# Cross-attention with a Mamba block between: the product with the values moved between the two halves of the scores

## The chip, the cores and the metric

The kernel runs on one core of a Trainium2 chip. The metric is the device time of one execution in microseconds (us), the median of several. TensorE does the matrix products, VectorE (DVE) the row maxima and the divisions, ScalarE (ACT) the exponentials, GpSimd (POOL) converts masks and splits numbers into parts, SyncE (SP) issues the transfers.

## What is computed

Sixteen batch elements go through two layers one after the other. Layer 0 is masked cross-attention with 16 heads of 16 channels (512 queries, 1601 keys), an output projection, a residual and a layer norm. Layer 1 is a Mamba-2 block and then a second cross-attention with 8 heads of 32 channels over the same context:

```
scores = einsum('bhqd,bhkd->bhqk', Q, K) / sqrt(HD)
scores = where(mask == 0, -1e9, scores)
ctx    = einsum('bhqk,bhkd->bhqd', softmax(scores), V)
```

Everything is float32; products of higher accuracy are built from bfloat16 or fp32r parts that are stacked along the contraction.

## The kernel before

A hardware loop runs over the 16 batch elements. In one pass the heads are worked off in six groups of four (`GH = 4`): groups `gi` 0 to 3 are layer 0 (`G0 = 4`), then comes the Mamba block and the raw scores of layer 1, then groups 4 and 5 are layer 1. I number them first to sixth in the text. Each group walks over `KT = 13` tiles of 128 keys.

For one key tile TensorE computes the transposed scores (keys on partitions, 512 queries on columns) of the four heads, in two halves of two heads (`scores`, L899). In layer 0 a head is two matmuls, L910 with the keys and L912 that adds the mask; in layer 1 it is one, L914. The halves have two PSUM banks each: banks 0 and 1, and 2 and 3. ScalarE turns each half into exponentials with one instruction of 128x1024 elements (L1281) that goes to the SBUF tile `PR[:, t % 2]`. Then TensorE multiplies the exponentials with the values (`times_v`, L920, matmuls of L939) and accumulates in bank 6; in layer 1 a second set of matmuls with ones (L944) accumulates the sums in bank 7. `times_v` of tile `t - 1` is issued behind both halves of the scores of tile `t`.

Engines follow their own instruction streams in program order and meet at semaphores:

- `s_s` counts halves of scores done; each exponential waits for its half.
- `s_p` counts exponentials done. A half waits for the exponential of the same half of the tile before (L905), since that one read its banks. `times_v` waits for both exponentials of its tile (L931).
- `s_pv` counts tiles multiplied; the exponentials of tile `t` wait until the product of tile `t - 2` has released its half of `PR` (L1278).
- After the last tile ScalarE copies bank 6 to `ctxn` (L1286). In groups 1 to 3 `spread_sums` (L951) of the group before then multiplies that copy, and VectorE divides (`divide`, L1502: a reciprocal and a product).

Beside this work runs a second stream: the row maxima of the raw scores of layer 0. An entry is one TensorE matmul (L876, into bank 4 or 5 in turn) and one VectorE reduction over it (L1468); an entry needs the reduction of the entry before the last. A planner written as the table `CUTS` (L395) spreads 260 entries over the tiles of the groups. Each tile has six slots, and `between(t, slot)` issues what the table puts there. In the kernel before, slots 0 to 3 stand behind the four heads of the tile's scores and slots 4 and 5 behind the product with the values. The first, second, third, fifth and sixth group carry about 4 to 5 entries a tile, but the third has none from tile 10 on and the sixth two a tile before tile 4; the fourth group has none at all. VectorE walks through the same table, with the division in front of slot 4 of tile 0.

The first group also projects the values of layer 0, one tile at a time, between the scores and `times_v` (L990, matmuls of L857). The sixth group stops in tile 4 for `back()` (L963), five key projections of the next batch element, which wait for transfers and for ScalarE and GpSimd.

The lines that matter most:

```python
if n >= 2:
    pe.wait_ge(s_p, b * 2 * NG * KT + n - 1)                    # L905, a half of scores
pe.wait_ge(s_p, b * 2 * NG * KT + (gi * KT + t + 1) * 2)        # L931, the product
act.wait_ge(s_s, b * 2 * NG * KT + (gi * KT + t) * 2 + half + 1)  # L1280, an exponential
```

Of the kernel before, what the change touches and what calls it, by code (L numbers as in the profile page):

```python
# [26 lines left out]
P = 128  # L27
H0, HD0 = 16, 16
H1, HD1 = 8, 32
GH = 4  # L30
G0, G1 = H0 // GH, H1 // GH
NG = G0 + G1
# [9 lines left out]
SROWS = KROWS + NPART  # L42
# [3 lines left out]
SROWS1 = RROWS1 + NPART1  # L46
# [4 lines left out]
def xattn_mamba(nc, x, xt, ctxt, mask, maskt, mask1, wq0, bq0, wk0, bk0, wv0, bv0, wo0, bo0, ln_g, ln_b,  # L51
# [6 lines left out]
    KT = -(-S // P)  # L58
# [27 lines left out]
    with ExitStack() as ctx:  # L86
# [29 lines left out]
        identb = sb("identb", [P, P], BF16)  # L116
# [56 lines left out]
        def at_offset(name, shape, dt, off):  # L173
            return nc.alloc_sbuf_tensor_at(name, shape, dt, offset=off)

        KS = [at_offset(f"KS{i}", [P, GH, SP], BF16, (k_first, k_slots, k_slots + kslot, k_slots + 2 * kslot)[i])
              for i in range(G0)]
        QS = [at_offset(f"QS{i}", [P, GH, T], BF16, (q_first, q_slots, q_slots + qslot, q_slots + 2 * qslot)[i])
              for i in range(G0)]
        KS1 = [at_offset(f"KS1_{g}", [P, GH, SP], F32R, k_slots + 2 * g * kslot) for g in range(G1)]  # L180
        QS1 = [at_offset(f"QS1_{g}", [P, GH, T], F32R, q_slots + 2 * g * qslot) for g in range(G1)]
# [9 lines left out]
        maskk = at("maskk", [P, KT, T], BF16)  # L191
# [36 lines left out]
        ps = ctx.enter_context(nc.psum_tensor("ps", [P, 8, 512], F32))  # L228
# [39 lines left out]
        s_s = sem("s_s")  # L268
        s_p = sem("s_p")
# [556 lines left out]
        def _(pe):  # L826
# [69 lines left out]
                                   KS1[g][0:RROWS1, h, cc[e]:cc[e] + CW], start=True, stop=True)  # L896
                mm.then_inc(s_r1, 1)

            def scores(b, gi, t, between):  # L899

                for half in range(2):
                    n = (gi * KT + t) * 2 + half

                    if n >= 2:
                        pe.wait_ge(s_p, b * 2 * NG * KT + n - 1)  # L905
                    for e in range(2):
                        h = 2 * half + e
                        o = ps[:, 2 * half + e, :]
                        if gi < G0:
                            pe.matmul(o, KS[gi][0:SROWS, h, t * P:(t + 1) * P], QS[gi][0:SROWS, h, :],  # L910
                                      start=True, stop=False)
                            mm = pe.matmul(o, identb[:, :], maskk[:, t, :], start=False, stop=True)  # L912
                        else:
                            mm = pe.matmul(o, KS1[gi - G0][0:SROWS1, h, t * P:(t + 1) * P], QS1[gi - G0][0:SROWS1, h, :],  # L914
                                           start=True, stop=True)
                        if e == 1:
                            mm.then_inc(s_s, 1)
                        between(t, h)

            def times_v(b, gi, t, between):  # L920
                if t == 0:

                    if gi == G0:
                        pe.wait_ge(s_vfree, (b + 1) * KT)
                    else:
                        pe.wait_ge(s_ctxn, LEAD + b * NG + gi)
                    if gi > G0:
                        pe.wait_ge(s_scopy, b * G1 + gi - G0)
                if gi == 0:
                    pe.wait_ge(s_projfree, b * KT + t + 1)  # L930
                pe.wait_ge(s_p, b * 2 * NG * KT + (gi * KT + t + 1) * 2)  # L931
                for j in range(GH):
                    if gi < G0:
                        h = gi * GH + j
                        l = v0[:, t, h * VW:h * VW + 32]
                    else:
                        h = (gi - G0) * GH + j
                        l = v1[:, t, h * HD1:(h + 1) * HD1]
                    mm = pe.matmul(ps[32 * j:32 * j + 32, 6, :], l, PR[:, t % 2, j, :],  # L939
                                   start=(t == 0), stop=(t == KT - 1), tile_position=(0, 32 * j))  # L940
                if gi >= G0:
                    between(t + 1, 4)
                    for j in range(GH):
                        mm = pe.matmul(ps[32 * j:32 * j + 32, 7, :], ones[:, 0:32], PR[:, t % 2, j, :],  # L944
                                       start=(t == 0), stop=(t == KT - 1), tile_position=(0, 32 * j))
                mm.then_inc(s_pv, 1)
                if gi < G0:
                    between(t + 1, 4)
                between(t + 1, 5)

            def spread_sums(b, g):  # L951

# [6 lines left out]
            def group(b, gi):  # L959
                pos = gi - G0 if gi >= G0 else gi + G1  # L960
                be = b + 1 if gi >= G0 else b

                def back():  # L963
                    for j, item in enumerate(BACK):
                        if j == 0:
                            pe.wait_ge(s_rawfree, LEAD + be * NENT + FIRST1)
                        project(be, item, 4 + (FIRST1 + j) % 2, BACK[j - 2] if j >= 2 else None)

                def between(t, slot):
                    if pos == 1 and (t, slot) == (BACK_STEP, 0):  # L970
                        back()
                    for e in beside[pos].get((t, slot), ()):
                        if pos == 1 and e in (FIRST1, FIRST1 + 1):
                            pe.wait_ge(s_rest, rests(be, BACK[e - FIRST1 + 2]) + 1)
                        entry(be, e)

                if gi < G0:
                    pe.wait_ge(s_mload[gi], LEAD + (b + 1) * 16)
                    pe.wait_ge(s_stack[gi], LEAD + (b + 1) * STACK)
                    pe.wait_ge(s_slot, b * G0 + gi + 1)  # L980
                else:
                    pe.wait_ge(s_mload1[gi - G0], LEAD + (b + 1) * 16 * NPART1)
                for t in range(KT + 1):
                    if t < KT:
                        scores(b, gi, t, between)
                    if t == 0 and 0 < gi < G0:
                        spread_sums(b, gi - 1)
                    if gi == 0 and t < KT:
                        project(b, V0[t], 7, V0[t - 1] if t else None)
                    if t >= 1:  # L990
                        times_v(b, gi, t - 1, between)
                    else:
                        between(0, 4)
                        between(0, 5)

            def window_sums(b, c):

# [389 lines left out]
        def _(dve):  # L1387
# [127 lines left out]
            def group(b, gi):  # L1515
                pos = gi - G0 if gi >= G0 else gi + G1
                be = b + 1 if gi >= G0 else b
                for t in range(KT + 1):
                    for slot in range(SLOTS):
                        if t == 0 and slot == GH and gi not in (0, G0):  # L1520
                            divide(b, gi - 1)
                        if gi == 0 and slot == GH and t < KT:
                            take_v0(b, t)
                        for e in beside[pos].get((t, slot), ()):
                            entry(be, e)
# [6 lines left out]
            with dve.Fori(0, B) as b:  # L1532
# [4 lines left out]
                for i in range(QT):  # L1537
                    n = b * QT + i + 1
# [197 lines left out]
```

## Time and profile before

| what | value |
|---|---|
| time, median of 3 runs | 9346.83 us (9342.91 to 9347.22) |
| the profiled execution: its time / its span | 9338.74 us / 9336.7 us |
| TensorE (PE) busy | 7945.1 us, 85% |
| VectorE busy | 5175.2 us, 55% |
| ScalarE busy | 3325.7 us, 36% |
| mean granted TensorE clock | 0.88 of full |

The profile is one execution. Busy times are shares of the span; PE is matmuls and PEld the weight loads beside them. A row of the timeline says when an instruction started, how long it took, and in square brackets how long its engine had been idle and what ended that. Matmuls overlap: the length of one holds its way through the array, so the distance between the starts of two is what one costs, and idle time of TensorE is partly hidden in these lengths. Lines joined as x2 or x8 are several instructions of one kind in a row.

### The profile page before, as it was taken

How to read it: one execution, taken by the hardware profiler on the slowest of the kernel's cores; microseconds unless marked ns; L12 is line 12 of the kernel's file. 1: busy time of each engine (PE TensorE's matmuls, PEld its weight loads, DVE VectorE, ACT ScalarE, POOL GpSimd, SP SyncE). 2: the span in 40 equal slices, each digit the busy share in tenths (PEclk: the TensorE clock that was granted, in tenths of full speed). 3: DMA queues.
4: the chain of work that ended last, by engine and by line, in shares of the span. 5: the costliest groups of instructions: out<-in, count | busy, mean ns of one | idle time of the engine just before them, and what ended most of it. 6: DMA issues, size and time to landing. Idle time of an engine off the chain costs nothing.

```text
span 9336.7 us, 126518 instructions
## 1 busy us (share of the span) xinstructions
PE 7945.1 (85%) x36866; PEld 3514.3 (38%) x36866; DVE 5175.2 (55%) x12793; ACT 3325.7 (36%) x4038; POOL 1900.6 (20%) x1759
## 2 busy tenths in 40 slices
PE   4988888897888979889888898888889888897888
PEld 1343433334333343433434334343343433334343
DVE  4566465565655556455563656646556565555645
ACT  1424334242342424324243342433424234242432
POOL 3030220402113031130302203022040211303113
PEclk6989889898997979989798898988989899897998
DMA  4131331413204042131322313133141320404213
GB/s 81 20 68 31 46 56 20 70 28 57 52 12 77 21 65 44 22 70 24 68 35 41 60 20 66 32 46 55 20 70 28 57 52 12 77 21 65 44 21 70
DMA packets 217075, 425.44 MB, mean 46 GB/s; under 512 B 35797, under 2 KB 126839, under 8 KB 216067
## 3 DMA queue, kind: packets, MB, share of 16 engines
q1 hardware_dynamic: 216399, 417.03, 26.5%
q8 instruction: 351, 5.75, 0.3%
q14 instruction: 325, 2.66, 0.1%
HBM read 194.50 MB, written 8.51 MB: 22 GB/s over the span
## 4 chain that ended last, share of the span: by engine, by line
PE 54%; issue 15%; DVE 13%; DMA 8%; POOL 5%; SPq 3%; ACT 1%; DVEq 0%; POOLq 0%; ACTq 0%
PE ps L939 13%; PE ps L876 10%; PE ps L910 7%; PE ps L912 7%; DMA stage<-in_mask 5%; DVE mx L1497 5%; PE ps L944 4%; PE ps L857 3%; PE ps L914 3%; DVE rs L1510 2%; PE ps L895 2%; DMA KS<-const_krows 1%; PE ps L1054 1%; DVE xc L1609 1%; PE ps L1204 1%
## 5 line engine op out<-in xcount | busy, mean ns | idle before, releaser
L1281 ACT ACTIVATE PR<-ps 128x1024 f32<-128x1024 f32 x2496 | 2501.3, 1023 | 3177.1 <-PE ps L912 1691.1
L1468 DVE CUSTOM_DVE_ANT_0 ps<-ps,maskq 128x402 f32<-128x402 f32 x4201 | 2412.5, 587 | 1685.4 <-PE ps L876 1544.5
L876 PE MATMUL ps<-KS,QS 96*128 96x402 bf16 x4201 | 1464.1, 357 | 360.2 <-DVE mx L1468 261.7
L939 PE MATMUL ps<-PR,vbuf 128*32 128x512 f32 x9984 | 1376.9, 624 | 5.1 <-ACT PR L1281 5.1
L910 PE MATMUL ps<-QS,KS 99*128 99x512 bf16 x3328 | 1286.7, 387 | 15.1 <-DVE xres L1693 14.9
L912 PE MATMUL ps<-maskk,identb 128*128 128x512 bf16 x3328 | 1281.9, 385 | 0.0
L876 PEld LDWEIGHTS ps<-KS,QS 96*128 96x128 bf16 x4201 | 402.7, 99 | 1984.8 <-DVE mx L1468 1301.4
L1497 DVE TENSOR_REDUCE mx<-ps 128x2 f32<-128x804 f32 x1024 | 930.6, 987 | 305.7 <-PE ps L895 305.6
L895 PE MATMUL ps<-KS,QS 97*128 97x402 f32 x2048 | 818.6, 543 | 181.6 <-DMA QS<-const_krows 96.6
L670 POOL TENSOR_TENSOR khl<-rest,khl 128x402 fp32r<-128x402 f32 (+1 forms) x128 | 123.2, 962 | 3392.3 <-ACT rest L1247 3392.3
L914 PE MATMUL ps<-QS,KS 99*128 99x512 f32 x1664 | 757.6, 530 | 20.7 <-DVE small L1494 10.9
L895 PEld LDWEIGHTS ps<-KS,QS 97*128 97x128 f32 x2048 | 465.0, 273 | 525.5 <-DVE mx L1497 402.3
L1510 DVE RECIPROCAL rs<-ps 128x512 f32<-128x512 f32 x64 | 214.9, 3358 | 743.1 <-PE ps L957 743.1
L1468 DVE DVE_READ_ACCUMULATOR2_ANT mx<- 128x1 f32 x4201 | 594.1, 141 | 0.0
L857 PE MATMUL ps<-ctxs,wk_s 128*128 128x402 f32 (+1 forms) x1056 | 454.1, 563 | 101.0 <-ACT rest L1247 66.0
L654 POOL TENSOR_SCALAR maskq<-stage 128x402 bf16<-128x402 int32 (+1 forms) x272 | 425.8, 1565 | 520.1 <-DMA stage<-in_mask 509.1
L910 PEld LDWEIGHTS ps<-QS,KS 99*128 99x128 bf16 x3328 | 328.0, 99 | 491.6 <-ACT PR L1281 178.2
L654 POOL TENSOR_SCALAR maskk<-stage 128x512 bf16<-128x512 int32 (+1 forms) x238 | 428.2, 1799 | 236.2 <-DMA stage<-in_maskt 228.5
L944 PE MATMUL ps<-PR,ones 128*32 128x512 f32 x3328 | 458.8, 625 | 0.0
L857 PE MATMUL ps<-wv_s,ctxs 128*128 128x256 f32 (+1 forms) x1664 | 435.2, 399 | 8.2 <-ACT rest L1247 8.2
L912 PEld LDWEIGHTS ps<-maskk,identb 128*128 128x128 bf16 x3328 | 331.2, 100 | 282.1 <-issue 15.4
L914 PEld LDWEIGHTS ps<-QS,KS 99*128 99x128 f32 x1664 | 336.6, 210 | 159.3 <-issue 96.1
(179 smaller groups left out, 6970.9 us busy)
## 6 DMA issues: line engine op xcount, KB each, us to landing
KS<-khl SPq DMA_DIRECT2D x402, 200.1 KB
KS<-khl SPq DMA_DIRECT2D x96, 800.5 KB
stage<-in_maskt SPq DMA_DIRECT2D x204, 256.0 KB
stage<-in_mask SPq DMA_DIRECT2D x204, 201.0 KB
ctxs<-in_ctxt SPq DMA_DIRECT2D x17, 1601.0 KB, 16.8
QS<-qhl SPq DMA_DIRECT2D x402, 64.0 KB
QS<-q1hl SPq DMA_DIRECT2D x96, 256.0 KB
win_s<-in_w_in SPq DMA_DIRECT2D x16, 1288.0 KB, 5.7
```

The costliest lines, as they stand in the source:

```text
L654: nc.gpsimd.tensor_scalar(dst, stage[0:rows, n % 2, 0:w], 0.0, MASKED, ALU.is_equal, ALU.mult)\
L857: mm = pe.matmul(o, l, r, start=(k == 0), stop=(k == DT - 1))
L876: pe.matmul(ps[:, bank, 0:w], QS[gi][0:KROWS, h, i * P:(i + 1) * P], KS[gi][0:KROWS, h, c0:c0 + w], start=True, stop=True).then_inc(s_raw, 1)
L895: mm = pe.matmul(ps[:, bank + e, 0:CW], QS1[g][0:RROWS1, h, i * P:(i + 1) * P], KS1[g][0:RROWS1, h, cc[e]:cc[e] + CW], start=True, stop=True)
L910: pe.matmul(o, KS[gi][0:SROWS, h, t * P:(t + 1) * P], QS[gi][0:SROWS, h, :], start=True, stop=False)
L912: mm = pe.matmul(o, identb[:, :], maskk[:, t, :], start=False, stop=True)
L914: mm = pe.matmul(o, KS1[gi - G0][0:SROWS1, h, t * P:(t + 1) * P], QS1[gi - G0][0:SROWS1, h, :], start=True, stop=True)
L939: mm = pe.matmul(ps[32 * j:32 * j + 32, 6, :], l, PR[:, t % 2, j, :], start=(t == 0), stop=(t == KT - 1), tile_position=(0, 32 * j))
L944: mm = pe.matmul(ps[32 * j:32 * j + 32, 7, :], ones[:, 0:32], PR[:, t % 2, j, :], start=(t == 0), stop=(t == KT - 1), tile_position=(0, 32 ...
L1281: nc.scalar.activation(PR[:, t % 2, 2 * half:2 * half + 2, :], ps[:, 2 * half:2 * half + 2, :], ACT.Exp, scale=scale).then_inc(s_p, 1)
L1468: nc.vector.tensor_tensor_reduce(src, src, maskq[:, i, c0:c0 + w], 1.0, -3.0e38, ALU.add, ALU.max, mx[:, c, h * QT + i:h * QT + i + 1]).th ...
L1497: nc.vector.tensor_reduce(mx[:, 2 * c:2 * c + 2, h * QT + i], ps[:, bank:bank + 2, 0:CW], AX.X, ALU.max)\
```

## The change

In each tile `scores` is called twice, for one half each, and what stood behind both halves now stands between them. Before, a tile was: first half, second half, (value projection,) product of tile `t - 1`. Now it is: first half, (value projection or `spread_sums`,) product of tile `t - 1`, second half. The last product of a group stands alone in a fourteenth step in both kernels. The slots are renumbered in the order of the stream: 0 and 1 behind the heads of the first half, 2 and 3 behind the product, 4 and 5 behind the heads of the second half. In layer 1 slot 2 stands between the product and the sums with ones. `CUTS` is unchanged. On VectorE the division and the addition of the value bias stand in front of slot 2 instead of slot 4. Nothing else changes: not the waits' conditions, not the number of instructions, not any other engine's stream.

```diff
-            def scores(b, gi, t, between):
-                for half in range(2):
-                    n = (gi * KT + t) * 2 + half
+            def scores(b, gi, t, half, between):
+                n = (gi * KT + t) * 2 + half
...
-                        between(t, h)
+                    between(t, 4 * half + e)
...
                 if gi >= G0:
-                    between(t + 1, 4)
+                    between(t + 1, 2)
...
                 if gi < G0:
-                    between(t + 1, 4)
-                between(t + 1, 5)
+                    between(t + 1, 2)
+                between(t + 1, 3)
...
                 for t in range(KT + 1):
                     if t < KT:
-                        scores(b, gi, t, between)
+                        scores(b, gi, t, 0, between)
                     if t == 0 and 0 < gi < G0:
                         spread_sums(b, gi - 1)
                     if gi == 0 and t < KT:
                         project(b, V0[t], 7, V0[t - 1] if t else None)
                     if t >= 1:
                         times_v(b, gi, t - 1, between)
                     else:
-                        between(0, 4)
-                        between(0, 5)
+                        between(0, 2)
+                        between(0, 3)
+                    if t < KT:
+                        scores(b, gi, t, 1, between)
...
-                        if t == 0 and slot == GH and gi not in (0, G0):
+                        if t == 0 and slot == 2 and gi not in (0, G0):
                             divide(b, gi - 1)
-                        if gi == 0 and slot == GH and t < KT:
+                        if gi == 0 and slot == 2 and t < KT:
                             take_v0(b, t)
```

## Rows read from the trace of the kernel before

**Rows 1.** The page, part 1: busy time, share of span, instructions of each engine
```profile
PE 7945.1 (85%) x36866; PEld 3514.3 (38%) x36866; DVE 5175.2 (55%) x12793; ACT 3325.7 (36%) x4038; POOL 1900.6 (20%) x1759
```

**Rows 2.** Stretches of one batch: length, busy of each engine, PEclk, DMA, GB/s
```profile
3058.00:3120.00 62.00, 59.43 (x319) 25.52 (x319) 41.75 (x134) 26.61 (x26) 2.79 (x4) 1.00 0.23 39
3128.00:3131.40 3.40, 3.29 (x14) 0.99 (x14) 1.87 (x7) 0.70 (x1) 0.00 (x0) 0.52 0.00 0
3225.80:3263.80 38.00, 37.84 (x214) 11.64 (x210) 4.05 (x2) 25.79 (x27) 0.00 (x0) 1.00 0.00 1
3400.00:3487.00 87.00, 68.08 (x162) 37.62 (x162) 61.42 (x74) 9.12 (x16) 40.58 (x35) 0.68 0.52 99
3510.00:3545.00 35.00, 34.72 (x220) 10.81 (x212) 21.37 (x70) 15.67 (x16) 10.70 (x7) 1.00 0.13 35
```

**Rows 3.** Groups by line, whole span: busy us, mean ns, idle before, releasers
```profile
L939 PE MATMUL ps<-PR,vbuf 128*32 128x512 f32 x9984 | 1376.9, 624 | 5.1 <-ACT PR L1281 5.1
L910 PE MATMUL ps<-QS,KS 99*128 99x512 bf16 x3328 | 1286.7, 387 | 15.1 <-DVE xres L1693 14.9 <-issue 0.2
...
L914 PE MATMUL ps<-QS,KS 99*128 99x512 f32 x1664 | 757.6, 530 | 20.7 <-DVE small L1494 10.9 <-ACT PR L1281 9.8
...
L910 PEld LDWEIGHTS ps<-QS,KS 99*128 99x128 bf16 x3328 | 328.0, 99 | 491.6 <-ACT PR L1281 178.2 <-issue 74.9
```

**Rows 4.** Timeline, TensorE, fourth group: start, length, engine, line, operation, count
```profile
3253.03 1.06 PE L939 MATMUL ps<-PR,vbuf 128*32 128x512 f32 x8
3254.03 0.39 PE L910 MATMUL ps<-QS,KS 99*128 99x512 bf16 x1
...
3254.48 0.38 PE L910 MATMUL ps<-QS,KS 99*128 99x512 bf16 x1
...
3255.35 0.38 PE L910 MATMUL ps<-QS,KS 99*128 99x512 bf16 x1
...
3255.88 1.07 PE L939 MATMUL ps<-PR,vbuf 128*32 128x512 f32 x8
```

**Rows 5.** Timeline, an exponential that stands alone and the product before it
```profile
3173.55 0.38 PE L912 MATMUL ps<-maskk,identb 128*128 128x512 bf16 x1
...
3173.97 1.02 ACT L1281 ACTIVATE PR<-ps 128x1024 f32<-128x1024 f32 x1 [0.52 <-PE ps L912]
```

**Rows 6.** Timeline, all engines, from the third group's last tile into the fourth
```profile
3222.83 1.94 ACT L1281 ACTIVATE PR<-ps 128x1024 f32<-128x1024 f32 x2 [0.91 <-PE ps L912]
...
3223.59 1.07 PE L939 MATMUL ps<-PR,vbuf 128*32 128x512 f32 x8
...
3224.82 1.07 PE L939 MATMUL ps<-PR,vbuf 128*32 128x512 f32 x8 [0.16 <-ACT PR L1281]
...
3225.82 0.39 PE L910 MATMUL ps<-QS,KS 99*128 99x512 bf16 x1
...
3225.95 0.60 ACT L1286 ACTIVATE ctxn<-ps 128x512 f32<-128x512 f32 x1 [1.19 <-PE ps L939]
```

**Rows 7.** Timeline, TensorE, a second-group tile with raw scores between
```profile
3168.70 0.38 PE L910 MATMUL ps<-QS,KS 99*128 99x512 bf16 x1
...
3170.44 1.07 PE L939 MATMUL ps<-PR,vbuf 128*32 128x512 f32 x8
```

**Rows 8.** Timeline, TensorE, first group: the value projection
```profile
3103.07 1.03 PE L857 MATMUL ps<-wv_s,ctxs 128*128 128x256 f32 x4
```

**Rows 9.** Timeline, TensorE, a layer-1 tile of the fifth group
```profile
3531.14 0.77 PE L914 MATMUL ps<-QS,KS 99*128 99x512 f32 x2
...
3532.32 0.54 PE L914 MATMUL ps<-QS,KS 99*128 99x512 f32 x1
3532.79 1.06 PE L939 MATMUL ps<-PR,vbuf 128*32 128x512 f32 x8
```

**Rows 10.** Chain of waits in order of time, after the fifth group's end
```profile
3554.50 7.61 DMA KS<-const_krows
```

**Rows 11.** Timeline, TensorE, sixth group, tile 4: back()'s first two projections
```profile
3558.61 2.86 PE L857 MATMUL ps<-ctxs,wk_s 128*128 128x402 f32 x8
```

More of the change, by code:

```diff
@@ L897, in entry1 @@
                 mm.then_inc(s_r1, 1)
-            def scores(b, gi, t, between):
-                for half in range(2):
-                    n = (gi * KT + t) * 2 + half
[L904 to L917, printed above, removed]
-                        between(t, h)
+            def scores(b, gi, t, half, between):
+                n = (gi * KT + t) * 2 + half
+                if n >= 2:
+                    pe.wait_ge(s_p, b * 2 * NG * KT + n - 1)
+                for e in range(2):
+                    h = 2 * half + e
+                    o = ps[:, 2 * half + e, :]
+                    if gi < G0:
+                        pe.matmul(o, KS[gi][0:SROWS, h, t * P:(t + 1) * P], QS[gi][0:SROWS, h, :],
+                                  start=True, stop=False)
+                        mm = pe.matmul(o, identb[:, :], maskk[:, t, :], start=False, stop=True)
+                    else:
+                        mm = pe.matmul(o, KS1[gi - G0][0:SROWS1, h, t * P:(t + 1) * P], QS1[gi - G0][0:SROWS1, h, :],
+                                       start=True, stop=True)
+                    if e == 1:
+                        mm.then_inc(s_s, 1)
+                    between(t, 4 * half + e)
             def times_v(b, gi, t, between):
```

## The prediction, made before the changed kernel was run

> **What bounds the kernel now.** I read the busy times first: TensorE is busy 85% of the span and every other engine far less [rows 1]. The kernel is a chain through TensorE unless a stretch says otherwise. So I asked next for stretches of one batch element. In the attention groups TensorE has almost no idle time: in the fourth group it is busy 37.84 of 38.00 us at the full clock of 2.4 GHz (a granted clock of 1.00), in the fifth, tiles 5 to 12, 34.72 of 35.00 us. The raw scores of layer 1 are another kind of stretch, 68.08 of 87.00 us at a mean clock of 0.68 [rows 2]; the change does not touch it. The question is then what the matmuls of the groups wait for. The product with the values waited for an exponential 5.1 us in the whole run and the layer-1 scores 9.8 us; the layer-0 scores had their 14.9 us from VectorE at a batch's start, with 0.2 us of issue left over [rows 3]. So the waits on ScalarE that a new order could take away are about 15 us of 9339, or 0.16%. What the reader is to see: the order before has hardly a wait to remove, and the change can only be judged by the waits that it makes.
>
> **The cycle of one exponential.** The distances that I need are between starts, since a matmul's length holds its way through the array. In layer 0 a head of scores costs TensorE 0.44 us (3254.03 to 3254.48, 3254.48 to 3255.35 for two). A product with values costs 1.00 us before the next head can start (3253.03 to 3254.03). From the start of the fourth head to the product behind it stand 0.53 us (3255.35 to 3255.88), which is 0.44 and 0.09 of change-over [rows 4]. An exponential that stands alone starts 0.42 us after the start of the second matmul of its half's last head and takes 1.02 us [rows 5]. That second matmul starts half a head, 0.22 us, after the first. The product starts 0.05 us after the exponential's end (3222.83 + 1.94 = 3224.77, against 3224.82) [rows 6]. The sum of 0.22, 0.42, 1.02 and 0.05 is **1.71 us from the start of a half's last head to the start of the product that needs it**.
>
> Before, between these two stood the whole next tile's scores (and mostly a product). After, in a tile's cycle the order is: second half of `t - 1`, first half of `t`, product of `t - 1`. The cover is three heads (the last of the second half and the two of the first) with the entries among them, 1.31 us and the change-over of 0.09. The same distance stands in the trace of before, as that from the start of the second head of a tile to the product: 3254.48 to 3255.88, 1.40 us [rows 4]. TensorE takes matmuls in order, so behind a product that waits nothing else goes on: two heads of the second half, the entries and through them VectorE wait too.
>
> **Inside the groups, part by part.**
> - Fourth group, no entries: 1.71 - 1.40 = 0.31 us in each of 12 tiles, 3.72 us a batch element.
> - Third group: tiles 10 to 12 have no entries either, 3 x 0.31 = 0.93 us. Its other tiles and the second group have two entries or more among the three heads (an empty slot comes at most every third). One such tile shows 3168.70 to 3170.44, 1.74 us of cover [rows 7], 0.03 more than needed: nothing. What hides the exponential here are the two entries at 0.17 us each, and without them it costs the 0.31 us.
> - First group: the value projection stays in front of the product, 1.03 us of matmuls [rows 8], so there is cover to spare: nothing.
> - Fifth group (layer 1): a head is one matmul, and cover comes from entries and from the waits on VectorE among them. In tile 10 the second head ends at 3531.14 + 0.77 = 3531.91 and the product starts at 3532.79, 0.88 us of cover [rows 9], where 0.04 (0.42 after a start is 0.04 after the end of a matmul of 0.38), 1.02 and 0.05, together 1.11 us, are needed: 0.23 us. I read the twelve tiles in all 16 batch elements in this way; five fall short by 0.11 to 0.23, and the sum is 0.8 to 1.0 us. I take 1.0. Since the VectorE queue can be a little differently placed, the bounds are 0 (all covered) and, with no entry among the heads, 12 x 0.7 = 8 us (two heads at 0.77 - 0.54 = 0.23 and 0.47 from the last to the product against 1.65).
> - Sixth group: tiles 1 to 3 are sparse and would lose 1.1 us, but in tile 4 `back()` waits for a chain that starts at the end of the fifth group: the key transfers land at 3554.50 + 7.61 = 3562.11 [rows 10], and ScalarE can empty no projection before. TensorE had issued the first two from 3558.61 on, in 2.86 us [rows 11]; the first was thus done about 2 us early, and a delay of 1.1 us is hidden. Without that cover it costs 1.1 us. Of tiles 5 to 12 three fall short by 0.11: 0.33 us.
>
> Together 3.72 + 0.93 + 1.0 + 0.33 = 6.0 us a batch element.
>
> **At the end of each group.** The last product (tile 12) had in front of it the second half of tile 12 and the product of tile 11. That product has moved up in front of the half, so that the last one follows directly behind the half it needs. It has to stand 1.71 us behind the last head instead of 0.53: 1.18 us of waiting. Slot 5 of tile 12 holds no entry in any group, so nothing else fills it. From this goes what the old order lost. In the third and fourth group the last product had waited already: 3223.59 to 3224.82 is 1.23 us against 1.00 [rows 6], so the net is 0.95 each. In the first two an entry stood between the two products, with one more change-over of 0.10: 1.08 each. In layer 1 the last head stands 0.47 us ahead of its product (3532.32 to 3532.79) [rows 9] and needs 0.54 + 0.04 + 1.02 + 0.05 = 1.65: 1.18 each. Together 2 x 0.95 + 2 x 1.08 + 2 x 1.18 = 6.4 us.
>
> **What moves at no cost.** `spread_sums` now comes behind the first half of a group's tile 0. It needs ScalarE's copy, which ends at 3225.95 + 0.60 = 3226.55, 0.73 us behind the first head's start at 3225.82 [rows 6]; two heads take 0.87. So 0.09 us is left over, and the price if that goes is a tenth of a microsecond, 48 times. The division starts a half earlier, and the entries held up behind it are those of slots 2, 4 and 5 instead of 4, 5 and 1: in both orders TensorE gets two entries and two heads further before it stops, so the stop moves and does not grow. The cyclic spacing of slots is the same two places on, so entries queue before VectorE as before. No transfer is issued or moved; SP and POOL wait for `s_pv` only at group ends and see them a microsecond later.
>
> **The sum.** (6.0 + 6.4) x 16 = 198 us. On the profiled execution's 9338.74 us this gives 9537; the median of the runs is 8 us above that execution, so I say 9545 us, 2.1% slower.
>
> **A rule against the change.** The clock is the second way in which waits cost. In the stretch 3128.0 to 3131.4, behind a stop of TensorE for VectorE's division, the granted clock was 0.52, the lower level of 1.2 GHz; in the fifth group, whose clusters have short waits for VectorE, it was 1.00 [rows 2]. The Trainium skill (TensorE: Matmul & The Clock Gate, "A second HAM failure mode: psum-queue depth-cycling") says that TensorE which idles briefly and often between groups of matmuls, cycling through PSUM banks, can swing between half and full clock although no single gap is long. By this rule the new short waits would cost more than their length; by the fifth group's row they don't. No row shows a fully loaded group with a wait of 1.2 us at its end.
>
> **The rivals.**
> - *The clock falls at each group's end.* One fall like that of 3128 to 3131.4 is 3.4 us at about half speed, 1.7 us of work lost. Six a batch element are 10.2 us, 163 us in all: 9708 us. For it: TensorE now idles 1.2 us in about 5. Against it: the clock of 1.00 in all groups with waits below half a microsecond.
> - *The waits inside the groups are absorbed.* The exponential's time would hide behind small waits of VectorE and the change-overs, and only the group ends pay: 6.4 x 16 = 102 us, 9449 us. For it: the second group's margin is within 0.03 us of deciding, and layer 1 waits on VectorE anyway. Against it: the fourth group has no VectorE work to hide behind.
> - *Faster.* The place is the weight load in front of the first head of a tile. PEld rows put 178.2 us in L910 down to the exponentials [rows 3]; if these are real waits at the scores, hidden by modelled matmul ends, the product between the halves gives each exponential another microsecond, and they go. Less the 102 us of the group ends that is 76 us gained: 9271 us. It decides where a half starts at an exponential's end. Against it: the exponentials of a tile end well ahead of the next tile's first head (3222.83 + 1.94 = 3224.77 against 3225.82), so the wait is a label and not the last to end.
> - *The change doesn't do what it says:* the exponential pair would still run as one, because the first half's exponential is late. Then each tile runs as before and only the order differs: no change, 9347 us. Against it: a lone exponential starts at once when its half is done [rows 5].
>
> **How the numbers follow.** Forecast 0.74; clock 0.08; absorbed 0.11; faster 0.04; no effect 0.03. I take as no change what lies within 0.2%, 19 us, which is what a measurement of this kernel can tell. Faster by more than that: 0.04, same: 0.03, slower: 0.93. The forecast's own range is 9500 to 9600: fourth group and group ends are firm (3.72 + 6.4 = 10.1 us, 162 us in all), layer 1 may be 0 to a few us a batch element inside the groups. The range for 8 in 10 reaches a bit further, towards the absorbed case and towards the clock: 9465 to 9640.
>
> **What would show it.** Right: L939 idle before, released by L1281, grows from 5.1 us to some 150 to 230 us; the fourth group takes about 38.0 + 3.7 + 1.0 = 42.7 us; in its tiles products stand 3.15 us apart instead of 2.85; exponentials come one by one, 0.04 us after their half; the last product of a group stands 1.71 us behind the last head. Wrong: the clock in the fourth group below 1.00 (first rival), the first or second group longer by more than 1.5 us (the entries don't cover, then up to 12 x 0.3 x 2 x 16 = 115 us more), or the fourth group no longer than before.

## The result, and the profile after

| | median | ratio to the kernel before, 95% interval |
|---|---|---|
| before, beside it | 9346.17 us (9342.91 to 9347.22) | |
| changed | 9526.53 us (9522.92 to 9530.21, 4 runs) | 1.0194, 1.0176 to 1.0211 |

The forecast was 9545 us; the kernel is 180 us slower, where 198 were forecast. The profiled executions, 9336.7 and 9528.2 us of span, are 191.5 us apart.

First the groups by line of the changed kernel, to be set against [rows 3] (busy us, mean ns, idle before, releasers). L938 is the product with the values, L909 and L913 are heads of scores.

```profile
L938 PE MATMUL ps<-PR,vbuf 128*32 128x512 f32 x9984 | 1384.8, 628 | 190.6 <-ACT PR L1282 184.7
L909 PE MATMUL ps<-QS,KS 99*128 99x512 bf16 x3328 | 1275.9, 383 | 15.0 <-DVE xres L1694 14.8 <-issue 0.2
...
L913 PE MATMUL ps<-QS,KS 99*128 99x512 f32 x1664 | 756.1, 526 | 21.0 <-DVE small L1495 11.1 <-ACT PR L1282 10.0
...
L909 PEld LDWEIGHTS ps<-QS,KS 99*128 99x128 bf16 x3328 | 326.4, 98 | 509.6 <-ACT PR L1282 201.2
```

The wait of the product for the exponential went from 5.1 to 184.7 us, within the 150 to 230 that the prediction asked for. The scores' waits (14.8, 10.0) stayed. So did the PEld figure on which the rival of a faster kernel stood: it was 178.2 and is 201.2. It never marked a wait that a new order takes away.

The timeline of the fourth group, which carries nothing but scores and products, TensorE and then ScalarE, against [rows 4]:

```profile
3326.26 1.07 PE L938 MATMUL ps<-PR,vbuf 128*32 128x512 f32 x8 [0.24 <-ACT PR L1282]
3327.26 0.39 PE L909 MATMUL ps<-QS,KS 99*128 99x512 bf16 x1
...
3328.58 0.38 PE L909 MATMUL ps<-QS,KS 99*128 99x512 bf16 x1
...
3329.41 0.64 PE L938 MATMUL ps<-PR,vbuf 128*32 128x512 f32 x4 [0.24 <-ACT PR L1282]
```
```profile
3328.34 1.94 ACT L1282 ACTIVATE PR<-ps 128x1024 f32<-128x1024 f32 x2 [1.22 <-PE ps L911]
```

Products stand 3.15 us apart (3326.26 to 3329.41) where they stood 2.85. The bracket says 0.24, since the end of the matmul before hides the rest of the 0.31. The exponential did not come one by one, as the prediction had it: the second half's runs from 3328.34 and the first half's of the next tile, ready meanwhile, follows at once. Only the first of the pair is waited for.

The end of that group, against [rows 6]:

```profile
3334.01 0.38 PE L909 MATMUL ps<-QS,KS 99*128 99x512 bf16 x1
...
3334.65 1.02 ACT L1282 ACTIVATE PR<-ps 128x1024 f32<-128x1024 f32 x1 [1.22 <-PE ps L911]
3335.73 1.06 PE L938 MATMUL ps<-PR,vbuf 128*32 128x512 f32 x8 [1.11 <-ACT PR L1282]
```

From the last head to the last product are 1.72 us; 1.71 were worked out. Now the stretches of the same batch element (length; busy PE, PEld, DVE, ACT, POOL; PEclk, DMA share, GB/s; first group, fourth group, fifth group), to [rows 2]:

```profile
3122.70:3184.30 61.60, 59.09 (x319) 25.58 (x319) 41.33 (x134) 26.61 (x26) 2.78 (x4) 1.00 0.24 40
...
3294.00:3336.73 42.73, 38.73 (x214) 11.44 (x210) 4.05 (x2) 25.90 (x27) 0.00 (x0) 1.00 0.00 1
3561.07:3619.40 58.33, 55.55 (x316) 17.45 (x316) 34.12 (x112) 25.95 (x26) 25.19 (x14) 0.94 0.18 58
```

The fourth group has 42.73 us, forecast 42.7, and its clock stayed at 1.00 although TensorE now idles 4 of 43 us. The rule on micro-idle and the clock (the Trainium skill, TensorE: Matmul & The Clock Gate, "A second HAM failure mode: psum-queue depth-cycling") doesn't show inside this group.

I read start and end of every group in all 16 batch elements of both traces. Change in us for each batch element, mean of 16:

| | 1st | 2nd | 3rd | 4th | behind 4th | 5th | 6th | behind 6th | sum |
|---|---|---|---|---|---|---|---|---|---|
| forecast | 1.08 | 1.08 | 1.88 | 4.67 | 0 | 2.18 | 1.51 | 0 | 12.4 |
| measured | -0.31 | 1.24 | 2.48 | 4.79 | 1.56 | 1.32 | 1.42 | -0.49 | 12.0 |

The sum is good in part because misses of both signs met: the first and the fifth group are better than forecast, the third and the stretch behind the fourth worse.

Part of these differences is the clock and not the waits. A granted clock c over a stretch of l us means that 2 x l x (1 - c) us of it ran at the lower level of 1.2 GHz. From the granted clock of all 16 batch elements, the lower level lasts 4.1, 6.4, 9.6 and 8.5 us in the second, third, fifth and sixth group before, and 3.6, 3.6, 7.9 and 6.8 us in the changed kernel; it is absent from the fourth group in both. So I also compare batch elements with the same time at the lower level. In this way the six groups cost -0.31, 1.4, 3.0, 4.79, 2.1 and 1.3 us.

### The profile page after: what moved, and what is told of

Same layout as the page of the kernel before. It is cut to its first block, busy times and chain, and to the rows that moved or that the text cites. A ratio compares the mean times of both kernels' runs of the same rounds, so it can differ in the third digit from the quotient of the medians.

```text
span 9528.2 us, 126278 instructions
## 1 busy us (share of the span) xinstructions
PE 7966.6 (84%) x36866; PEld 3501.8 (37%) x36866; DVE 5160.2 (54%) x12793; ACT 3329.6 (35%) x4038; POOL 1900.4 (20%) x1759
## 4 chain that ended last, share of the span: by engine, by line
PE 52%; issue 14%; DVE 12%; DMA 8%; ACT 6%; POOL 5%; SPq 3%; DVEq 0%; POOLq 0%; ACTq 0%
PE ps L938 13%; PE ps L876 9%; PE ps L909 6%; PE ps L911 6%; DMA stage<-in_mask 5%; DVE mx L1498 5%; ACT PR L1282 5%; PE ps L943 4%; PE ps L857 4%; PE ps L913 3%; DVE rs L1511 2%; PE ps L895 2%; DMA KS<-const_krows 1%; PE ps L1055 1%; DVE xc L1610 1%
## 5 line engine op out<-in xcount | busy, mean ns | idle before, releaser
L876 PE MATMUL ps<-KS,QS 96*128 96x402 bf16 x4201 | 1443.7, 353 | 360.4 <-DVE mx L1469 255.2
L938 PE MATMUL ps<-PR,vbuf 128*32 128x512 f32 x9984 | 1384.8, 628 | 190.6 <-ACT PR L1282 184.7
L909 PE MATMUL ps<-QS,KS 99*128 99x512 bf16 x3328 | 1275.9, 383 | 15.0 <-DVE xres L1694 14.8
L913 PE MATMUL ps<-QS,KS 99*128 99x512 f32 x1664 | 756.1, 526 | 21.0 <-DVE small L1495 11.1
L909 PEld LDWEIGHTS ps<-QS,KS 99*128 99x128 bf16 x3328 | 326.4, 98 | 509.6 <-ACT PR L1282 201.2
L938 PEld LDWEIGHTS ps<-PR,vbuf 128*32 128x32 f32 x9984 | 199.3, 109 | 662.2 <-ACT PR L1282 568.1
```

Source lines behind the costliest of these rows:

```text
L876: pe.matmul(ps[:, bank, 0:w], QS[gi][0:KROWS, h, i * P:(i + 1) * P], KS[gi][0:KROWS, h, c0:c0 + w], start=True, stop=True).then_inc(s_raw, 1)
```

## The experiments

All are variants of the kernel before in which one condition says which tiles are split (first half, product, second half); with `True` it is the change. Each ratio is to the kernel before as measured beside that run, 9349 to 9356 us in the median. Changes of a group or a stretch are means of 16 batch elements of one profiled execution against the one of the kernel before.

```diff
+        def split_tile(gi, t):
+            return ...            # gi: group 0 to 5, t: key tile 0 to 12
...
-                        scores(b, gi, t, between)
+                    split = t < KT and split_tile(gi, t)
+                    s = 2 if split else 4
+                        scores(b, gi, t, (0,) if split else (0, 1), between)
...
+                    if split:
+                        scores(b, gi, t, (1,), between)
```

### Only the last tile put back

```diff
+            return t < KT - 1
```

> The changed kernel, with tile 12 of every group in the old order (both halves, then the product of tile 11, then that of tile 12), the rest split. My theory: the group ends cost 6.4 us a batch element as in the prediction, the product of tile 11 gets its cover back in the third and fourth group (2 x 0.31 us), and the clock no longer falls behind the fourth group (about 1.2 us a batch element, read from the changed kernel's trace). Together 8.2 x 16 = 131 us less than the changed kernel's 9526: about 9395 us. Rival (the cost lies inside the groups, the ends are hidden by what follows): 9500 to 9526 us.

Measured 9403.17 us (9392.75 to 9411.88), ratio 1.0056 (1.0040 to 1.0071). About 70% of the loss go with tile 12 alone. The groups changed against the kernel before by -1.61, 0.30, 2.58, 3.79, -0.05 and 0.06 us, and the output projection behind the fourth starts 7.9 us after the last product in all 16 batch elements (in 14 before, and 8.4 in two), instead of 9.0 to 9.3 in 15. The third gave 1.0 us back at its end and lost 0.9 in its first tiles, behind the division: there the lower level of the clock lasted 6.6 us a batch element on average, where it was 3.6 in the changed kernel. The "0.31 back" in the fourth group did not come; its tile 12 shows why:

```profile
3279.12 0.38 PE L913 MATMUL ps<-QS,KS 99*128 99x512 bf16 x1
3279.32 1.94 ACT L1288 ACTIVATE PR<-ps 128x1024 f32<-128x1024 f32 x2 [1.22 <-PE ps L915]
...
3280.40 0.39 PE L913 MATMUL ps<-QS,KS 99*128 99x512 bf16 x1 [0.24 <-ACT PR L1288]
...
3281.37 1.82 PE L942 MATMUL ps<-PR,vbuf 128*32 128x512 f32 x12
```

The third head (3280.40) needs the banks that the same exponential empties, so the wait of 0.31 moved from the product to the head. I had overlooked that a half has two users of its exponential.

### The fourth group alone, with and without its last tile

```diff
+            return gi == G0 - 1
```


> The kernel before, with the new order in the fourth group alone (the one without raw scores), all 13 tiles. My theory: 12 x 0.31 + 0.95 = 4.67 us a batch element inside and at its end, and 1.2 us because the clock falls in the output projection behind it: 5.9 x 16 = 94 us, about 9440 us. Rival without the clock: 75 us, 9421 us. Rival in which the cost needs the VectorE stream (entries held up behind the waiting product): under 9360 us, since this group has no entries.

```diff
+            return gi == G0 - 1 and t < KT - 1
```


> As the run before in this list (new order in the fourth group alone), but its tile 12 in the old order. My theory: 11 products wait 0.31 us each, nothing at the end and no fall of the clock: 11 x 0.31 x 16 = 55 us, about 9401 us; the difference to the kernel with tile 12 split as well is then 0.31 + 0.95 + 1.2 = 2.5 us a batch element, 39 us. Rival (the clock falls because of the short waits inside the group, not because of the one at its end): the difference is only (0.31 + 0.95) x 16 = 20 us, and this kernel stands at 9420 us.

Measured 9434.09 us (9428.07 to 9436.95), ratio 1.0089 (1.0074 to 1.0105), and 9409.35 us (9404.25 to 9414.68), ratio 1.0060 (1.0045 to 1.0076). The fourth group was 4.79 us longer in the first, to the hundredth as in the changed kernel, and 3.79 us in the second: 12 waits of 0.31 inside (the twelfth at the third head, as above) and 1.0 for the end. The cost needs no VectorE work. The medians are 25 us apart, of which the group's end is 16. In the profiled executions, which are 14 us apart, the stretch behind the group adds nothing to that: it is 0.62 us longer than before in the first kernel and 1.10 us in the second. The output projection starts late (8.6 to 8.9 us) in 10 and in 7 of the 16 batch elements. So the clock falls there without the wait at the end too; my expectation of 39 us was wrong.

### The first group alone

```diff
+            return gi == 0 and t < KT - 1
```


> The kernel before, with the new order in the first group alone, tiles 0 to 11. The changed kernel's first group was 0.3 us shorter although its end should cost 1.1 us. My theory: the value projection covers the exponential, and the turn-over of the maxima and the odd entry wait now fall beside the product, 1.4 us a batch element: 22 us less, about 9324 us, faster than both kernels. Rival (chance placement, given back behind the group or by the clock): 9340 to 9350 us, no change.

Measured 9325.54 us (9317.06 to 9329.66, 7 runs), ratio 0.9972 (0.9961 to 0.9984): faster than both kernels. The group is 1.52 us shorter. The gain is one place in tile 4, where VectorE ends the maxima of one group with five small instructions. Before (TensorE and VectorE, in the old order):

```profile
3083.02 0.26 DVE L1437 TENSOR_REDUCE mxr<-mx 128x16 f32<-128x64 f32 x1
...
3084.76 0.34 PE L876 MATMUL ps<-KS,QS 96*128 96x402 bf16 x1 [0.52 <-DVE mx L1468]
3084.94 1.03 PE L857 MATMUL ps<-wv_s,ctxs 128*128 128x256 f32 x4
```

After:

```profile
3146.92 0.26 DVE L1438 TENSOR_REDUCE mxr<-mx 128x16 f32<-128x64 f32 x1
3146.96 1.02 PE L857 MATMUL ps<-wv_s,ctxs 128*128 128x256 f32 x4
```

Before, the chain fell among the heads and the next entry waited; after, it runs beside the value projection, where nobody needs VectorE. The cyclic spacing of slots is the same, as I had argued, but the long entries are single events, and the shift by two slots moved them.

### Filling the waits

Two raw-score-shaped matmuls more in each tile of the fourth group, in the new and in the old order, with one wait at the group's start until bank 5 is free:

```diff
+                        if gi == G0 - 1 and h in (0, 3):
+                            pe.matmul(ps[:, 5, 0:CW], QS[gi][0:KROWS, 0, 0:P], KS[gi][0:KROWS, 0, 0:CW],
+                                      start=True, stop=True)
...
+                if gi == G0 - 1:
+                    pe.wait_ge(s_rawfree, LEAD + (b + 1) * NENT)
```


> The changed kernel with two more matmuls in every tile of the fourth group, of the shape of a raw-score entry (128x402, into the idle bank 5; nobody reads them), one behind the first and one behind the last head. Both stand between the last head of a tile and the product that waits for its exponential. My theory: they cost 0.17 us each but fill the wait of 0.31 us, so a tile goes from 3.16 to about 3.19 us and the kernel takes 9526 + 13 x 0.03 x 16 = about 9533 us. Rival (TensorE's own stream is the bound in the new order too, and the 0.31 us are an added cost of changing over between kinds of matmul): 13 x 0.34 x 16 = 71 us more, 9597 us.

> The kernel before with the same two matmuls in every tile of the fourth group: the control. Both theories expect them at full price here, since TensorE waits for nothing: 13 x 0.34 x 16 = 71 us, about 9418 us. If they come out well below that, the price of 0.17 us was wrong and the run beside it has to be read anew.

Measured in the new order 9500.53 us (9494.12 to 9517.93), ratio 1.0163 (1.0146 to 1.0180), in the old one 9427.51 us (9421.83 to 9439.33), ratio 1.0083 (1.0066 to 1.0100). In the old order the price is full, 4.32 us in the fourth group. In the new one the group grew from 4.79 to 5.37 us over the kernel before, 0.58 instead of 4.32. TensorE in the new order with filling:

```profile
3308.28 1.06 PE L944 MATMUL ps<-PR,vbuf 128*32 128x512 f32 x8
...
3310.16 0.33 PE L923 MATMUL ps<-KS,QS 96*128 96x402 bf16 x1
...
3310.77 0.33 PE L923 MATMUL ps<-KS,QS 96*128 96x402 bf16 x1
...
3311.47 1.06 PE L944 MATMUL ps<-PR,vbuf 128*32 128x512 f32 x8
```

No bracket stands at the product any more, and a tile takes 3.19 us, as expected. This is the direct proof that the 0.31 us are a wait for the exponential. The total is 26 us below the changed kernel's although work was added: the late starts of the output projection are 3 of 16 here, and the fifth and sixth group are 0.4 us shorter each (in the fifth the lower level of the clock lasted 6.8 us instead of 7.9). In the control 4 of 16 starts were as late as 9.3 us although no product waits there.

### The group ends alone

```diff
+            return t == KT - 1
```


> The kernel before with only tile 12 of every group split. Inside a group nothing is early: the product of tile 11 still has a whole old tile in front. My theory: 6.4 us a batch element at the group ends and up to 1.2 us for the clock behind the fourth group: 102 to 121 us, about 9460 us. Rival (the waits of the whole tile row build on each other, so the ends alone cost less than the difference of 123 us between the changed kernel and the one with tile 12 put back): under 9420 us.

Measured 9447.95 us (9445.73 to 9460.90), ratio 1.0104 (1.0087 to 1.0121). The groups grew by 1.19, 1.10, 0.84, 1.06, 0.92 and 0.61 us, 5.7 together where 6.4 were forecast, and the stretch behind the fourth by 1.88. Layer 1 carries the shortfall: forecast 1.18 each. Most of it is the clock: between batch elements with the same time at the lower level the fifth group grew by 1.14 us and the sixth by 1.05.

### What the clock behind the fourth group hangs on

The same matmul six times in front of the last product of the fourth group (with the same wait for bank 5), and four float32 ones behind the group, where TensorE idles for the division:

```diff
+                if gi == G0 - 1 and t == KT - 1:
+                    for _ in range(6):
+                        pe.matmul(ps[:, 5, 0:CW], ...)
```


> The changed kernel with six such matmuls (1.0 us) in front of the last product of the fourth group, where it waits 1.1 us for its exponential. The group stays as long as it was. My theory of the clock: it falls to the lower level in the output projection because TensorE idles at the group's end and again behind it for the division; with the first idle time filled it stays up, and the projection starts 7.9 us behind the last product in all batch elements instead of 9.1 to 9.3: 1.2 x 16 = 19 us less, about 9507 us. Rival (the clock falls for the waits of the whole group, or for the division's wait alone): no change, 9526 us.

```diff
                 fill(1)
+                pe.wait_ge(s_rawfree, LEAD + (b + 1) * NENT)
+                for _ in range(4):
+                    pe.matmul(ps[:, 5, 0:D], ident[:, :], ctxs[:, 0, 0:D], start=True, stop=True)
                 pe.wait_ge(s_rs, b * NG + G0)
```


> The changed kernel with four extra float32 matmuls (128x256, about 1.9 us together, into an idle bank) behind the fourth group, where TensorE idles 2.2 us for the division in front of the output projection. Filling the wait at the group's end instead left the clock falling in 14 of 16 batch elements. Theory A (the clock falls for the idle time before the division is done): the output projection starts 7.9 to 8.1 us behind the last product in all batch elements, 1.2 x 16 = 19 us less, about 9507 us. Theory B (the place where it falls is set elsewhere and this filling only shifts it): 9520 to 9535 us, with starts at both 8 and 9 us.

Measured 9521.23 us (9513.70 to 9527.91), ratio 1.0180 (1.0163 to 1.0197), and 9437.47 us (9434.90 to 9441.56), ratio 1.0093 (1.0077 to 1.0108). Filling the end of the group changed next to nothing: 13 of 16 starts stayed late (the 14 that the next expectation names was a miscount). Filling the idle time before the division put all 16 at 7.9 us, as theory A had it, and gave 89 us instead of 19. The stretches from the last product of the fourth group on, changed kernel first (the last three numbers are PEclk, DMA share, GB/s):

```profile
3335.73:3343.73 8.00, 5.10 (x17) 2.12 (x18) 4.05 (x2) 1.50 (x3) 1.03 (x1) 0.92 0.00 0
3343.73:3347.73 4.00, 4.00 (x14) 2.92 (x14) 0.45 (x2) 0.90 (x2) 0.90 (x1) 0.73 0.01 4
...
3368.73:3378.73 10.00, 10.00 (x31) 7.33 (x31) 0.38 (x2) 1.79 (x4) 0.00 (x0) 0.50 1.04 114
```
```profile
3303.49:3311.49 8.00, 6.82 (x27) 3.70 (x28) 4.05 (x2) 1.50 (x3) 1.04 (x1) 1.00 0.00 0
3311.49:3315.49 4.00, 4.00 (x20) 3.51 (x19) 1.46 (x4) 0.90 (x2) 0.90 (x1) 1.00 0.02 4
...
3336.49:3346.49 10.00, 10.00 (x37) 5.61 (x36) 2.79 (x14) 2.59 (x6) 0.00 (x0) 0.96 0.96 106
```

The clock stays at the upper level through the output projection. In the input projection of the Mamba block, 33 to 43 us behind the last product, it is 0.96 where it was 0.50 (and 0.52 in the kernel before), with nothing changed there: 3.7 us less than before the change over the whole stretch to the fifth group, 5.3 less than in the changed kernel. In that stretch the lower level lasts 86 us, where it is 95 before and 99 in the changed kernel. That second part was not expected by either theory. I can show that it happens and not why; the filling ends 28 us ahead of the input projection.

### Where the split pays: first, fifth and sixth group

```diff
+            return gi in (0, G0, G0 + 1) and t < KT - 1      # e9
+            return gi in (0, G0 + 1) and t < KT - 1          # e10
+            return gi == G0 + 1 and t < 4                    # e11
```


> The kernel before with the new order in tiles 0 to 11 of the first, fifth and sixth group. In the run with only tile 12 put back the fifth and sixth group were as long as before (-0.05 and +0.06 us) and the stretch behind the sixth was 1.1 us shorter. Theory A (that gain belongs to the order in the sixth group): about 1.1 x 16 = 18 us less than the first group alone gives, 9307 us, the fastest so far. Theory B (it comes from where the clock's level happens to change in that kernel): no gain over the first group alone, 9325 us.

> The kernel before with the new order in tiles 0 to 11 of the first and the sixth group, the fifth as before. It asks which part of the 9299 us belongs to the fifth group. Theory A (the stretch behind the sixth group is 1.1 us shorter because of the sixth group's own order): about 9300 to 9307 us. Theory B (the gain is where the clock's level changes, and moving the fifth group's products matters as much as the sixth's): 9320 to 9330 us, as with the first group alone.

> The kernel before with the new order in tiles 0 to 3 of the sixth group alone, the tiles in front of the stop for the transfers. The prediction held that 1.1 us of waits there are hidden by that stop: no change, 9345 to 9352 us on the scale of the kernel before. Rival (they are not hidden): 1.1 x 16 = 18 us more, 9365 us.

Measured 9299.47 us (9292.54 to 9314.76, 5 runs), ratio 0.9943 (0.9929 to 0.9956): the fastest of all, 0.57% below the kernel before. Then 9326.06 us (9323.53 to 9328.94, 7 runs), ratio 0.9971 (0.9960 to 0.9982), no more than the first group alone. And 9349.39 us (9342.64 to 9358.62, 11 runs), ratio 0.9999 (0.9990 to 1.0009): the waits in tiles 0 to 3 of the sixth group are hidden by the stop in tile 4, as predicted.

The fifth and sixth group were no shorter in the fastest kernel (-0.01 and 0.21 us); the stretch behind the sixth was, by 1.12 us. There TensorE idles for the division and then does the output projection. Before, and in the fastest kernel:

```profile
3620.00:3624.00 4.00, 3.39 (x8) 2.76 (x9) 0.98 (x2) 0.00 (x0) 0.00 (x0) 0.50 0.02 4
3624.00:3628.00 4.00, 3.07 (x9) 2.16 (x8) 1.27 (x3) 0.00 (x0) 0.00 (x0) 0.73 0.30 100
```
```profile
3609.00:3613.00 4.00, 3.50 (x9) 2.85 (x10) 0.86 (x2) 0.00 (x0) 0.00 (x0) 0.57 0.02 4
3613.00:3615.80 2.80, 1.81 (x10) 1.28 (x9) 1.27 (x3) 0.00 (x0) 0.00 (x0) 1.00 0.30 98
```

The clock comes back sooner: over all batch elements the lower level lasts 4.3 us behind the sixth group instead of 6.8. With the sixth group's order but not the fifth's it lasts 6.8 us and that stretch is as long as before (0.04 us). So it is theory B: the gain belongs to where the clock changes level, not to the order in the sixth group, and 1.12 of its 2.43 us a batch element are of this kind. They come with the order only by way of the clock: of all kernels here the two with the fifth and the sixth group split up to tile 11, this one and that with only the last tile put back, have the 4.3 us. The fifth group alone was not tried. Another 0.95 us between this kernel and that without the fifth group's split lie behind the fourth group, where neither changes anything.

## Why the prediction was right

- *What bounds the kernel, and no wait to remove:* right. The scores' waits are unchanged and 185 us of waits for the exponential are new.
- *1.71 us from a head to its product, 1.40 us of cover:* right to 0.01 us (3.15 and 3.16 us a tile; 1.72 at the end), and shown by filling the gap.
- *Fourth group 4.67 us:* 4.79, and alone it costs the same.
- *Second group nothing inside:* 0.30 us without its end, close to nothing, and the same at the same clock (52.8 to 53.1 us). *Sixth group hidden:* shown.
- *Third group 1.88:* 2.48, and this is partly luck. Where the lower level of the clock lasted 3.4 us (2 of 16 batch elements before, 15 in the changed kernel) the group takes 52.5 and 55.5 us, so the order costs 3.0 and the miss is 1.1. I had priced entries alike, but the last one of the raw scores (L871, the turn-over of the maxima) waits for VectorE's chain of small instructions. It stood behind the product of tile 8 and stands now between the heads of the second half, with one head for cover. TensorE before and after:

```profile
3213.78 1.07 PE L939 MATMUL ps<-PR,vbuf 128*32 128x512 f32 x8
3215.91 0.22 PE L871 MATMUL ps<-identb,nm 128*48 128x128 bf16 x1 [1.06 <-DVE nm L1450]
```
```profile
3279.40 0.38 PE L909 MATMUL ps<-QS,KS 99*128 99x512 bf16 x1
...
3281.62 0.22 PE L871 MATMUL ps<-identb,nm 128*48 128x128 bf16 x1 [1.62 <-DVE nm L1451]
```

  The wait is 0.56 us longer, half of what is missing. For the other half I have no shown cause.
- *First group 1.08:* -0.31, with the maxima's chain in a better place, 1.4 us.
- *Fifth group 1.0 inside:* on average nothing (-0.05 and -0.01 in the runs without split ends), but the price was right and the clock gave it back. The group begins at the lower level, and in every kernel its length follows how long that lasts, 0.44 to 0.50 us for each us. The kernel before, then the kernel with only the last tile put back, the whole group and its first 12 us:

```profile
2344.67:2400.81 56.14, 54.97 (x312) 18.19 (x316) 34.47 (x112) 25.82 (x26) 25.19 (x14) 0.93 0.20 60
2344.67:2356.67 12.00, 11.72 (x48) 4.60 (x48) 7.17 (x23) 5.68 (x6) 6.88 (x4) 0.65 0.28 90
```
```profile
7532.44:7589.57 57.13, 55.42 (x312) 17.56 (x316) 34.25 (x112) 25.82 (x26) 25.21 (x14) 0.93 0.21 59
7532.44:7544.44 12.00, 11.84 (x49) 3.89 (x53) 6.89 (x22) 5.04 (x5) 6.80 (x4) 0.65 0.30 90
```

  At the same clock (0.65) the split group is 0.99 us longer. On average the lower level lasts 9.6 us there before, and 7.3 and 7.4 in the two kernels with this split. With the end split too, the group costs 2.1 us at the same clock, where 2.18 were forecast. Why the clock rises sooner is not shown.
- *Group ends 6.4:* 5.7, the difference in layer 1, where most of it is the clock.
- *The clock:* as a rival I had it fall at each group's end for 163 us. At the ends a new fall shows behind one of the six, for 1.56 us or 25 us in all, and filling the end did not prevent it. Even that is not surely the wait's doing: with the fourth group in the old order the same stretch was 0.06, 0.47, 0.85 and 1.01 us longer in four kernels. My argument of a clock of 1.00 in all groups looked at parts of them; over whole groups it was 0.97, 0.94, 0.93 and 0.90 before in the second, third, fifth and sixth, and in the changed kernel these falls were shorter, which paid for part of the loss. No term of the sum had that. *Absorbed* (9449 us) and *faster* (9271 us) are refuted by the fourth group and by the PEld row. *The pair still runs as one* was half true and without effect: the pairs now cross tiles.

The luck in the total: the first group's 1.4 us and the third's 1.1 are misses of opposite sign, and the clock's loss behind the fourth group met its gains elsewhere.

What stays open: what sets the places where the clock changes level; why a filling moves them 28 us later, and why the late starts of the output projection are 15 of 16 with only the group ends split, but 3 of 16 with the same ends and the fourth group filled. The fastest kernel with the division's idle time filled as well was not tried.

## What to carry to other kernels

An instruction that waits on a strict queue should stand as far behind its producer as the producer's whole latency, read from starts in the trace; count what stands between the two in TensorE time before moving it, also in the last round of a loop, where the next round's work is missing. A move that costs in the stretches without side work can gain in those that have some: split the loop by stretch and try each. Long single events in a side stream (here a chain of five small VectorE instructions) can decide more than its average rate. And before a small change of a stretch is put down to an order, its granted clock is compared as well: here it hid a cost of 1.0 us in a group of 57.

## What the runs showed of the hardware that was not expected

Useless matmuls made a kernel faster: four of 128x256 in float32 for each batch element, placed in an idle time, took 89 us off 9526 (9437, still above the 9346 of the kernel before) and raised the mean granted clock from 0.885 to 0.895. Behind the sixth group a stop of TensorE of 5.5 us was followed by 4 us at the lower level of 1.2 GHz (0.50) and more at a mixed one (0.73), and where that level changes depends on the whole program: a stretch of unchanged code ran at 0.50 in one kernel and at 0.96 in another.
